# Rows of B gathered from a table in DRAM by an indirect DMA, in a grouped convolution with a dense layer and a low-rank term

### What is the reference?

```python
def cond(x, c, weight, c_weight, bias):                      # x [32, 128, 2048]
    out = conv(x, weight, padding=4, feature_group_count=4)  # 9 taps
    return out + (c @ c_weight.T)[:, :, None] + bias[None, :, None]

def ffn(x, weight, bias, lora_A, lora_B, starts):            # starts = 0, 2, 4, 6
    y = einsum('bsd,od->bso', x, weight) + bias
    seg = searchsorted(starts, arange(B), side='right') - 1
    adapter = clip(seg - 1, 0, 2)
    lo = einsum('bsr,bor->bso', einsum('bsd,brd->bsr', x, lora_A[adapter]), lora_B[adapter])
    return y + where((seg > 0)[:, None, None], lo, 0)

out = x + ffn(cond(x, ...), ...)
```

### Which lines change?

After the rows of B are scaled, SyncE stores all of `bst` to a table in DRAM of 384 rows (adapter x 128) of 2048 bf16. VectorE works out once, for each sample and partition, the row number (`row_i`); partitions without a row of the adapter get row 127. In each step from sample 1 on GpSimd waits until the low-rank products of the sample before are done, copies the sample's column of row numbers, drains, and issues an indirect DMA that fills `bsel`. The three selection passes of samples 1 to 31 leave VectorE's step; sample 0 keeps its own. The low-rank product waits for the semaphore of that DMA.

```diff
@@ -61,7 +61,7 @@
 
 LORA_ROWS = [(0, 1, 1), (16, 2, 1), (32, 1, 2), (48, 2, 2), (64, 3, 1), (96, 1, 3)]
 BIAS_ROW = 112
-STEP_LINKS = 32
+STEP_LINKS = 30
 BCOLS = P * 6 + L // P
 
 TOP = 13
@@ -75,10 +75,12 @@
 NIDX_O = EYE_O + P
 ROWSEL_O = NIDX_O + N
 BSEL_O = ROWSEL_O + 1
-PACK = BSEL_O + ADAPTERS
-
-
-def build(nc, xq_d, xr_d, wt_d, g_d, pack_d, la_d, lb_d, starts_d, bscr_d, out_d):
+ROWBASE_O = BSEL_O + ADAPTERS
+ROWSTEP_O = ROWBASE_O + 1
+PACK = ROWSTEP_O + ADAPTERS
+
+
+def build(nc, xq_d, xr_d, wt_d, g_d, pack_d, la_d, lb_d, starts_d, bscr_d, table_d, out_d):
     from contextlib import ExitStack
 
     with ExitStack() as ctx:
@@ -118,6 +120,9 @@
         b_mask = sb("b_mask", [P, N, ADAPTERS], F32)
         starts = sb("starts", [P, STARTS], I32)
         starts_f = sb("starts_f", [P, STARTS], F32)
+        row_f = sb("row_f", [P, N], F32)
+        row_i = sb("row_i", [P, N], I32)
+        row_n = sb("row_n", [P, 1], I32)
         cmax = sb("cmax", [P, 2, N], F32)
         pmax = sb("pmax", [P, 16], F32)
         amax = sb("amax", [P, 16], F32)
@@ -215,6 +220,10 @@
         diag_ready = sem("diag_ready")
         spread_done = sem("spread_done")
         wb_ready = sem("wb_ready")
+        bst_scaled = sem("bst_scaled")
+        rows_ready = sem("rows_ready")
+        s_table = sem("s_table")
+        s_bsel = sem("s_bsel")
 
         block = ctx.enter_context(nc.Block())
 
@@ -325,6 +334,9 @@
                     sp.wait_ge(s_store[0], 16 * n + 16)
                     sp.dma_start(residual(n + 1, 0), xr_d[n + 1, :, half(0)]).then_inc(s_xr[0], 16)
 
+            sp.wait_ge(bst_scaled, CHUNKS)
+            sp.dma_start(table_d.rearrange("(a p) s -> p a s", p=P),
+                         bst[:].rearrange("p (a s) -> p a s", a=ADAPTERS)).then_inc(s_table, 16)
             step(1, 1)
             with sp.Fori(0, (LOOP1 - LOOP0) // 2) as pair:
                 for par in range(2):
@@ -388,7 +400,19 @@
             for g in range(GROUPS):
                 low_y(2, 0, g)
 
+            def gather_b(n):
+
+                pool.wait_ge(out_done, 4 * n)
+                nc.gpsimd.tensor_copy(row_n[:], row_i[:, bass.ds(n, 1)])
+                nc.gpsimd.drain()
+                pool.indirect_dma_start(bsel[:], None, table_d,
+                                        bass.IndirectOffsetOnAxis(ap=row_n[:], axis=0)).then_inc(s_bsel, 16)
+
             def step(n, par, warm=False):
+                if not warm and n == 1:
+                    pool.wait_ge(rows_ready, 1)
+                    pool.wait_ge(s_table, 16)
+                gather_b(n)
                 if warm or 1 < n < N - 2:
                     spread_x_max(n, par)
 
@@ -671,7 +695,8 @@
 
             def scale_bst(j):
 
-                link(nc.vector.tensor_scalar(bst4[:, :, j, :], bst4[:, :, j, :], scl[:, WX[j]:WX[j] + 1], None, ALU.mult))
+                nc.vector.tensor_scalar(bst4[:, :, j, :], bst4[:, :, j, :], scl[:, WX[j]:WX[j] + 1], None,
+                                        ALU.mult).then_inc(bst_scaled, 1)
 
             def chunk_out(n, par, c):
                 h = c // 2
@@ -792,6 +817,15 @@
                 link(nc.vector.tensor_scalar(b_mask[:, :, a], lmask[:, a, :], pack[:, ROWSEL_O:ROWSEL_O + 1],
                                              pack[:, BSEL_O + a:BSEL_O + a + 1], ALU.mult, ALU.add))
             transpose_y(0, 0)
+            settle()
+            link(nc.vector.tensor_scalar(row_f[:], lmask[:, 0, :], pack[:, ROWSTEP_O:ROWSTEP_O + 1],
+                                         pack[:, ROWBASE_O:ROWBASE_O + 1], ALU.mult, ALU.add))
+            settle()
+            link(nc.vector.scalar_tensor_tensor(row_f[:], lmask[:, 1, :], pack[:, ROWSTEP_O + 1:ROWSTEP_O + 2],
+                                                row_f[:], ALU.mult, ALU.add))
+            settle()
+            nc.vector.scalar_tensor_tensor(row_i[:], lmask[:, 2, :], pack[:, ROWSTEP_O + 2:ROWSTEP_O + 3], row_f[:],
+                                           ALU.mult, ALU.add).then_inc(rows_ready, 1)
 
             dve.wait_ge(s_araw, 16)
             nc.vector.tensor_reduce(pmax[:, AX_:AX_ + 1], a_raw, AX.X, ALU.max,
@@ -873,7 +907,6 @@
                 if more:
                     combine_x(n + 1, nxt, 1)
 
-                select_b(n, [0] if first else range(ADAPTERS))
                 if more:
                     low_x(n + 1, nxt, 1)
                     if first:
@@ -881,8 +914,6 @@
                         stack_t(n, par)
                     conv_out(n + 1, nxt, 0)
                     combine_x(n + 1, nxt, 2)
-                    if first:
-                        select_b(n, [1])
                     low_y(n + 1, nxt, 0, first)
                     if ahead and not first:
                         x_max(n + 2, par)
@@ -892,8 +923,6 @@
                     stack_t(n, par)
                 if more:
                     combine_x(n + 1, nxt, 3)
-                    if first:
-                        select_b(n, [2])
                     low_y(n + 1, nxt, 1, first)
                     low_x(n + 1, nxt, 3)
                     conv_out(n + 1, nxt, 2)
@@ -1024,7 +1053,10 @@
             def lora(n, chunks):
 
                 pe.wait_ge(tt_ready, n + 1)
-                pe.wait_ge(bsel_ready, n + 1)
+                if isinstance(n, int) and n == 0:
+                    pe.wait_ge(bsel_ready, 1)
+                else:
+                    pe.wait_ge(s_bsel, 16 * n)
                 for c in chunks:
                     nc.tensor.matmul(out_ps[:, c, :], tt[:], bsel[:, c * CHUNK:(c + 1) * CHUNK], start=False,
                                      stop=True).then_inc(out_done, 1)
@@ -1113,6 +1145,11 @@
     pack[:BIAS_ROW, ROWSEL_O] = 1.0
     pack[BIAS_ROW:BIAS_ROW + 3, BSEL_O] = 1.0
 
+    pack[:BIAS_ROW, ROWBASE_O] = P - 1
+    pack[BIAS_ROW:, ROWBASE_O] = np.arange(BIAS_ROW, P)
+    for a in range(ADAPTERS):
+        pack[:BIAS_ROW, ROWSTEP_O + a] = a * P + np.arange(BIAS_ROW) - (P - 1)
+
     la = np.asarray(L0_ffn_lora_A).reshape(AR, KT // 2, 32, 2, POS).transpose(4, 2, 3, 1, 0).reshape(P, KT * AR)
 
     lb = np.zeros((P, BCOLS), f32)
@@ -1129,6 +1166,7 @@
         aps.append(nc.dram_tensor(f"in_{name}", a.shape, mybir.dt.from_np(a.dtype), kind="ExternalInput").ap())
     bscr = nc.dram_tensor("b_parts_scratch", (P, 3, BCOLS), BF16, kind="Internal").ap()
     out = nc.dram_tensor("out", (N, C, L), F32, kind="ExternalOutput").ap()
-    build(nc, *aps, bscr, out)
+    table = nc.dram_tensor("b_rows_table", (ADAPTERS * P, L), BF16, kind="Internal").ap()
+    build(nc, *aps, bscr, table, out)
     r = run_bass_kernel_spmd(nc, [arrays], core_ids=[0])
     return r.results[0]["out"]
```

### What does the profiler show before the change?

One profiled execution on the slowest core, in us unless ns is written; L12 is line 12 of the kernel. 1 busy time (PEld: TensorE's weight loads), 2 busy tenths in 40 slices (PEclk: granted clock), 3 DMA queues, 4 the chain that ended last, 5 costly groups with the idle time before them and its releaser, 6 DMA issues.

```text
span 1620.6 us, 23458 instructions
## 1 busy us (share of the span) xinstructions
PE 1589.5 (98%) x8818; PEld 811.6 (50%) x8818; DVE 1193.5 (74%) x2112; ACT 373.2 (23%) x480; POOL 66.9 (4%) x82
## 2 busy tenths in 40 slices
PE   7789999999999999999999999999999999999998
PEld 5434555555555555555555555555555555555554
DVE  7787878777778777778777778777777777777761
ACT  3751212222212122212122212222212221212210
POOL 2100000000000000000000000000000000000000
PEclk9889999999999999999999999999999999999999
DMA  9601222101222101222201222201222211222110
GB/s 397 231 29 34 79 79 78 54 39 63 78 78 78 65 35 55 78 78 78 74 30 52 78 78 78 78 35 42 78 78 78 78 39 39 78 78 78 52 46 33
DMA packets 28101, 121.56 MB, mean 75 GB/s; under 512 B 3632, under 2 KB 5936, under 8 KB 22960
## 3 DMA queue, kind: packets, MB, share of 16 engines
q1 hardware_dynamic: 27504, 120.12, 20.2%
q10 hardware_dynamic: 576, 1.16, 0.2%
HBM read 87.11 MB, written 34.16 MB: 75 GB/s over the span
## 4 chain that ended last, share of the span: by engine, by line
PE 92%; DMA 2%; DVE 2%; issue 2%; ACT 1%; POOL 1%; ACTq 0%; DVEq 0%
PE out_ps L982 27%; PE out_ps L988 26%; PE out_ps L984 26%; PE conv_ps L962 10%; PE out_ps L1029 2%; DMA bst<-in_lb 1%; DMA b_parts_scratch<-bst 1%; ACT wst L463 1%; DVE wst L665 1%; PE t_ps L975 0%; DVE bsel L693 0%; PE out_ps L1013 0%; PE t_ps L977 0%; ACT conv_ps L453 0%; DVE yy_mem L619 0%
## 5 line engine op out<-in xcount | busy, mean ns | idle before, releaser
L984 PE MATMUL out_ps<-wst,yt_mem 128*128 128x512 f16 x1984 | 589.3, 378 | 0.0
L982 PE MATMUL out_ps<-wst,yt_mem 128*128 128x512 f16 x1984 | 588.8, 378 | 0.0
L988 PE MATMUL out_ps<-wst,yt_mem 128*128 128x512 f16 x1984 | 588.7, 378 | 0.0
L984 PEld LDWEIGHTS out_ps<-wst,yt_mem 128*128 128x128 f16 x1984 | 192.3, 97 | 235.4
L627 DVE SCALAR_TENSOR_TENSOR yy_mem<-yy_mem,yb 128x256 f32<-128x256 f32 x240 | 105.7, 482 | 241.8 <-ACT yy_mem L418 241.8
L988 PEld LDWEIGHTS out_ps<-wst,yt_mem 128*128 128x128 f16 x1984 | 158.5, 97 | 175.6
L982 PEld LDWEIGHTS out_ps<-wst,yt_mem 128*128 128x128 f16 x1984 | 160.7, 97 | 153.9
L418 ACT ACTIVATE yy_mem<-conv_ps,es 128x512 f32<-128x512 f32 x120 | 82.4, 687 | 555.0 <-PE conv_ps L962 550.3
L411 ACT ACTIVATE xsp<-yy_mem,scl 128x1024 f16<-128x1024 f32 x120 | 137.8, 1149 | 292.1 <-DVE yy_mem L607 292.1
L611 DVE SCALAR_TENSOR_TENSOR xsp<-yy_mem,scl,xsp 128x1024 f16<-128x1024 f32 x120 | 153.7, 1281 | 57.0 <-ACT xsp L411 57.0
L962 PE MATMUL conv_ps<-xsp,g_sp 128*128 128x256 f16 x1440 | 176.6, 272 | 2.0 <-DVE yy_mem L619 2.0
(11 more groups left out here) (102 smaller groups left out, 860.6 us busy)
## 6 DMA issues: line engine op xcount, KB each, us to landing
xq<-in_xq SPq DMA_DIRECT2D x32, 1026.5 KB, 6.5
wst<-in_xr SPq DMA_DIRECT2D x62, 512.0 KB, 3.9
out<-wst SPq DMA_DIRECT2D x62, 512.0 KB, 2.6
wst<-in_wt SPq DMA_DIRECT2D x8, 2048.0 KB, 32.1
bst<-b_parts_scratch SPq DMA_DIRECT2D x18, 64.0 KB, 2.8
yy_mem<-in_xr SPq DMA_DIRECT2D x2, 512.0 KB, 9.4
out<-yy_mem SPq DMA_DIRECT2D x2, 512.0 KB, 2.9
xsp<-in_g SPq DMA_DIRECT2D x1, 768.0 KB, 5.2
```

Of the source, the lines that this page charges most:

```text
L982: nc.tensor.matmul(out_ps[:, c, :], yh, w_part(c, k, 0), start=(k == 0), stop=False)
L984: nc.tensor.matmul(out_ps[:, c, :], yh, w_part(c, k, 1), start=False, stop=False)
L988: nc.tensor.matmul(out_ps[:, c, :], yl, w_part(c, k, 0), start=False, stop=False)
```

### How long did it take before?

| | |
|---|---|
| time, median of 3 runs | 1621.28 us (1620.48 to 1621.41) |
| the profiled execution | 1622.67 us, its span 1620.6 us |
| TensorE (PE) busy | 1589.5 us, 98% of the span |
| VectorE (DVE) busy | 1193.5 us, 74% |
| ScalarE (ACT) busy | 373.2 us, 23% |
| GpSimd (POOL) busy | 66.9 us, 4% |
| chain of work that ended last | PE 92%, DMA 2%, DVE 2%, issue 2%, ACT 1%, POOL 1% |
| DMA | 121.56 MB, mean 75 GB/s |

### Did it help?

About level: a run takes 0.47% more time than it did.

With the change the kernel took 1629.23 us (median of 5 runs, 1628.85 to 1630.94) against 1621.28 us (5 runs, 1620.48 to 1621.97); the ratio is 1.0047, with a 95% interval of 1.0036 to 1.0058. It is slower by about 8 us. The profiled execution took 1630.69 us, with a span of 1628.8 us.

What follows compares the result with a forecast made beforehand. TensorE was taken to bound the steady samples. To 1621.3 us came 7.8 us for sample 1's late rows, with the gain already in it, making 1629.1, and a little for descriptors: 1629.5 us, range 1624.0 to 1637.0.

Steps and rivals of the forecast that it cites:

- Nothing to win in the loop: Looped samples: three passes fewer on VectorE are worth nothing; gathers, wanted some 40 us after their start, are hidden.
- The gain in sample 1: TensorE's 2.04 us wait for sample 2's convolution, behind a 2.34 us selection: nearly 2 us gained without the selections.
- The late gather: GpSimd's program: sample 1's gather stands behind sample 2's four subtractions, the last ending near 167.3; product asked for at about 165.2.
- The first term that missed: Sample 1, after the last subtraction: copy, drain and descriptors take 1.2 to 6.4 us, then the transfer 3.9 us.
- The upper bound: GpSimd's work before sample 1's transfer: at most 6.4 us, taken from the instructions at 134.71 and 141.10.
- The second term that missed: TensorE behind sample 1's wait: the prediction names no lower clock and gives it no time.
- 7.8 us of delay: Sample 1's low-rank product: rows land 5.2 to 10.4 us after the 167.17 of before, in the middle 7.8.
- single-row descriptors: Gather's descriptors of 128 single rows: a little over the 1629.1 us sum, giving 1629.5.
- its bounds for the landing: Sample 1's gathered rows land between 172.4 and 177.6 us.
- The rival that the forecast took most seriously: Sample 1: gather issued early enough to be hidden, only the 2 us left, for 1619.3 us; faster had chance 0.07.

### Why was the prediction right, and where two of its terms missed?

**The cause.** The kernel became slower by 8 us because the gather of sample 1 stood behind all four of GpSimd's subtractions for sample 2, so its rows landed at 172.97 us while TensorE was ready for them at 165.8. That wait of 7.31 us, and 2.3 us lost behind it to the lower clock, are more than the 1.85 us that the missing selection saved there. With the gather alone moved behind the first of the four subtractions the kernel took 1620.54 us against 1622.57 us of the kernel before on the same chip, ratio 0.9987 (0.9978 to 0.9996), and the wait and the lower clock were gone. The changed kernel has the ratio 1.0047.

**Nothing to win in the loop.** It was forecast that less work on VectorE would be worth nothing where TensorE never waits, and that looped gathers would be hidden. From sample 2 to sample 31 the traces show 1399.67 us before, 1399.66 us with the change, 1399.65 us with no selection at all, and 1399.66 or 1399.67 us wherever sample 1's gather was put. 161 us of VectorE's work bought nothing there.

**The gain in sample 1.** It was put at nearly 2 us. The wait on the convolution fell from 2.04 to 0.19 us, and with the selections left out and nothing in their place the kernel took 2.05 us less than before on the same chip. This step held. By the pace of its matmuls TensorE could have started the product at 165.63 in the changed kernel's own trace (165.20, and 0.43 for the pair that starts there), and not at 165.2; 0.31 us of that came ahead of the last-but-one convolution group (154.84 after 154.53), and with the gather moved that group was at 154.44, so it isn't the change's.

**The late gather.** That the gather would come behind the last subtraction was read from the order of GpSimd's instructions, and it decided the sign. The subtraction was expected to end near 167.3 and ended at 167.44.

**The first term that missed: from there to the landing.** The forecast took 1.2 to 6.4 us for the copy of the row numbers, the drain and the descriptors, and 3.9 us for the transfer, and went to the middle, 7.7 us together. Measured were 1.02 us to the issue and 4.51 us from the issue to the landing, 5.5 together; of descriptors no trace has a record of its own, and GpSimd's part of the issue took 1.29 us, within the 4.51. The upper bound came from a pair of operations with a drain between them that had 6.4 us from start to start (the first is an addition, and the forecast read it as a copy), and those were taken for what a copy and a drain can cost. The drain alone doesn't take that long: the gather has a drain too, and only 0.88 us stand between its copy and its issue. What stands in that pair is the change from an operation of two inputs to the reduction, with 6.20 us of idle time ahead of the reduction; nothing of that length stands ahead of the gather. With the gather moved to the front GpSimd was idle for 7.96 us behind it, ahead of the first operation of two inputs, and the kernel took 1630.84 us; with another such operation put in earlier the pause stood ahead of that one (7.24 us), none was left behind the gather, and it took 1624.38 us. What GpSimd does in these pauses, of 5.8 to 8.9 us from sample 1 on, isn't shown by any run. For the transfer the forecast took the 3.9 us of a load of 512 KB; here it was 4.51 us.

**The second term that missed: the clock.** The forecast had no term for it. TensorE ran at full clock before the wait; behind the 7.31 us without matmuls the pairs took 0.85 us where they had taken 0.43, up to 177, and the granted clock of 170 to 180 was 0.66. From the low-rank product to the first matmul of the next sample it took 4.22 us (173.11 to 177.33), before 2.16 us (167.17 to 169.33), and the pair behind that another 0.22 us more: 2.28 us. The product itself was 5.94 us late, and 5.94 + 2.28 is the 8.22 us of the whole. The trace ties the slower matmuls to the clock in time: pairs of 0.85 us and a granted clock of 0.50 from 171 to 177, pairs of 0.43 us before the pause and again from 178 on, and 1.00 from 160 to 170 and from 180 to 190. That the pause brought the clock down is read from the order, here and behind the pauses of 7.74 and 2.82 us in the experiments; what sets the clock isn't shown.

The two misses had about the same size and opposite signs: 7.8 us of delay and 0.4 us for single-row descriptors were forecast, 5.9 us of delay came, and the clock gave the other 2.3. The 0.4 us were a guess: no run shows single-row descriptors by themselves, only the 4.51 us from the issue to the landing that stood in the place of the forecast's 3.9. The forecast of 1629.5 us came as near to the measured 1629.23 us as it did by that luck, and its range, 1624 to 1637 us, was wider than the 1626.5 to 1631.7 us that its bounds for the landing give, with no term for the rest; the direction and the late gather behind it were read rightly. The rival that the forecast took most seriously, a gather early enough to be hidden and 2 us left as gain, is what the kernel does once that gather stands behind the first subtraction: 2.03 us less than before.

### What carries over to other kernels?

When work moves to an engine with little to do, its busy share is not the question: read its program in order and find what the new instruction stands behind the first time it is wanted. Here one of 31 gathers was late by seven microseconds, for the lines written ahead of the loop, and moving it by three operations turned a loss of 8 us into a gain of 2 us. Price a wait of several microseconds that you add on TensorE with the slower matmuls behind it, here 2.3 us on top of 7.3, and don't read the idle time of GpSimd ahead of a reduction, 6.20 us in the kernel before, as the cost of whatever else stands there.

### What did the runs show of the hardware?

- Where GpSimd went from elementwise operations of two inputs to a reduction over the partitions or back, with no longer wait between, 5.8 to 8.9 us of idle time stood from sample 1 on (6.20 and 7.43 us in the kernel before in sample 1; 7.96 and 8.90 us close behind a gather), and 10.7 to 11.9 us once at the start, ahead of the first operation of two inputs, with the DMA engines fully busy (a share of 1.01 to 1.02 from 20 to 33). A copy of row numbers right behind such an operation had none of it, and the indirect DMA followed the copy after 0.8 to 0.9 us.
- The indirect DMA of 128 rows of 4 KB took 1.0 to 1.6 us to issue on GpSimd and landed 5.2 to 8.1 us after its issue in samples 2 to 31 (median 6.7). The gather of sample 1, whose rows are the same one in 113 cases of 128, landed after 4.51 us; whether for that reason isn't shown.
- Pauses of TensorE of 7.31 and 7.74 us were followed by matmuls at the lower clock (0.50 from 171 to 177 in the changed kernel, 0.50 from 163.79 to 166.50 with the gather first of all), and so was one of 2.82 us, by 6 us of them (0.50 from 168.5 to 174.5); pauses of 2.04 and 1.62 us in two other kernels were followed by none (1.00 from 160 to 170 in both). Each is one execution.
